# Value bias copied into PSUM by ScalarE, query and output bias as one wide product per bank, in an attention and mixture-of-experts kernel

## The chip, the cores and the metric

The kernel runs on one core of one Trainium2 chip. The metric is the time of one execution on the device in microseconds (us), median of three runs. A core has TensorE (PE; its weight loads are listed as PEld), VectorE (DVE), ScalarE (ACT), GpSimd (POOL) and SyncE (SP, which here only issues transfers). All of them run their own instruction queues in order and wait for each other by semaphores.

## The reference, cut to what matters

Input x is (2, 4096, 256) in float32. An attention layer with a residual is followed by a routed mixture of 32 experts with a residual. The change is in the attention layer, where three matrix products have a bias that differs along the free dimension:

```
x = _ln(x, ln1_w, ln1_b)
qk = _silu(x @ Wqk.T + bqk)          # 64 wide
v = _silu(x @ Wv.T + bv)             # 512 wide
...
gate = _silu(x @ Wg.T + bg)
out = gate * (qo + lo)
out = out @ Wo.T + bo                # 256 wide
```

ln1_w is folded into the weights and ln1_b into the biases, so each product needs its weights and one bias row. The lin_kv sum over a whole batch of 4096 rows divides the attention in two phases per batch: phase A makes the heads, the values and the sum, phase B the gate, the blend and the output.

## The kernel before

A batch has NB = 8 blocks of 512 rows (TB = 4 tiles of 128 rows). Blocks are numbered g = 0 to 15, and m counts the steps of a phase. `attention` writes out the order for every engine: phase A of batch 0 (`step_a`, g = 0 to 7), phase B of batch 0 (`step_b`, with the router of older blocks mixed in, LAG = 4 steps), four steps `step_both` in which phase A of blocks 8 to 11 is mixed with the tail of batch 0, then `step_a` alone for blocks 12 to 15, phase B of batch 1, a tail mixed with the shared expert, then the expert loop and a last sum. Each engine has the same step functions in the same order, so the order of work in a step is that of the code.

In PE's `step_a` a step is: `turn_x(g + 1)` (transposes), `add_kv(g - 1)`, `turn_heads(g)` (transposes of the rotated heads into bank 3 and then bank 4), `queries(g + 1)`, `values(g)`, `score_products(g)`. ScalarE's is `x_out(g + 1)`, `query_high`, `silu_u(g + 1)`, four `values(g, t)`, `sqrt_x(g + 3)`. VectorE rotates the heads of block g + 1 (`rotate`) and then does `scores(g)`. GpSimd's is `normalise(g + 2)`, `heads(g + 1)` and, in batch 1, `scatter`, which issues indirect transfers of routed rows. `turn_heads(g)` waits for `rotate(g)` ahead of both banks and for `scores(g - 1)` ahead of bank 4.

The value product alternates between banks 0 and 1: PE waits until ScalarE's silu has read the bank two tiles ago, then adds up three products per tile in the bank. The first is the bias: an all-ones 128 x 128 stationary `ones_r` times `vb_r` (zero but for two rows, the high and the low part of the bias), in float32r (one record per product in the trace, where a float32 product leaves two), 512 columns. The other two are the float32 products with the weights. The query product does the same four times per block into four 64-column pieces of one bank, with a float32 bias product `ones_f` times `qb_f`. The output product `wo_` does it twice per bank, with 256 columns of `ob_r` each.

## Time and profile before

| | |
|---|---|
| time, median of 3 runs | 1762.97 us (1762.08 to 1763.81) |
| the profiled execution's own time | 1764.51 us |
| its span, first to last instruction | 1762.7 us |
| mean granted clock of TensorE in it | 0.954 |
| busy: PE / PEld / DVE / ACT / POOL | 91% / 79% / 57% / 52% / 55% |
| products with `vb_r` (L1553) | 64 |
| products with `qb_f` (L1519) | 64 (each float32 product leaves two records: 128) |
| products with `ob_r` (L1713) | 64 |

A share of busy time is an average over all stages. Durations of single instructions overlap with their neighbours on the same engine; in the chain of waits a step stands with the time it adds, which is what sums up to the span. Line numbers (L1553) are those of the kernel before. The granted clock is 1.00 for TensorE's upper level of 2.4 GHz and 0.50 for its lower of 1.2 GHz.

### The profile page before, as it was taken

How to read it: one execution, taken by the hardware profiler on the slowest of the kernel's cores; microseconds unless marked ns; L12 is line 12 of the kernel's file. 1: busy time of each engine (PE TensorE's matmuls, PEld its weight loads, DVE VectorE, ACT ScalarE, POOL GpSimd, SP SyncE). 2: the span in 40 equal slices, each digit the busy share in tenths (PEclk: the TensorE clock that was granted, in tenths of full speed). 3: DMA queues.
4: the chain of work that ended last, by engine and by line, in shares of the span. 5: the costliest groups of instructions: out<-in, count | busy, mean ns of one | idle time of the engine just before them, and what ended most of it. 6: DMA issues, size and time to landing. Idle time of an engine off the chain costs nothing.

```text
span 1762.7 us, 30320 instructions
## 1 busy us (share of the span) xinstructions
PE 1598.8 (91%) x11005; PEld 1388.5 (79%) x11005; DVE 999.1 (57%) x3034; ACT 916.0 (52%) x1694; POOL 968.1 (55%) x730
## 2 busy tenths in 40 slices
PE   4999999978999999888889999999999999999920
PEld 4555777655556777788889999999999999999920
DVE  5453148888842467765635555555555555555547
ACT  2342355564432566755435555555555555555545
POOL 2432014766885137653545767677677767776630
PEclk8999999988999999989999999999999999999965
DMA  4233334644447245444355677776886766766566
GB/s 159 96 132 119 126 114 161 207 149 160 162 175 259 88 165 179 137 149 157 116 194 148 150 169 153 187 168 137 189 183 168 168 170 157 151 156 149 116 164 248
DMA packets 176372, 279.14 MB, mean 158 GB/s; under 512 B 38459, under 2 KB 123879, under 8 KB 170589
## 3 DMA queue, kind: packets, MB, share of 16 engines
q1 hardware_dynamic: 107088, 193.91, 33.5%
q0 software_dynamic: 63168, 73.94, 19.9%
q10 hardware_dynamic: 5968, 9.34, 1.9%
q8 instruction: 89, 1.46, 0.3%
q14 instruction: 59, 0.48, 0.1%
HBM read 144.47 MB, written 186.52 MB: 188 GB/s over the span
## 4 chain that ended last, share of the span: by engine, by line
PE 75%; DVE 10%; ACT 8%; issue 2%; DMA 2%; POOL 1%; ACTq 0%; POOLq 0%; SPq 0%; DVEq 0%
PE bank L1500 14%; PE bank L1502 14%; PE bank L1501 14%; PE bank L1555 6%; PE bank L1665 5%; PE bank L1597 5%; PE bank L1715 3%; PE bank L1532 3%; PE bank L1683 3%; DVE st L972 2%; ACT yt L962 2%; ACT row L771 1%; PE bank L1521 1%; DVE x2r L1454 1%; PE bank L1702 1%
## 5 line engine op out<-in xcount | busy, mean ns | idle before, releaser
L623 POOL DMA_INDIRECT y_d<-eo,sx x320 | 501.7, 1568 | 240.0 <-ACT eo L932 126.8
L1500 PE MATMUL bank<-eh,wh 128*128 128x256 f32 x1536 | 452.5, 295 | 0.0
L1502 PE MATMUL bank<-eh,wl 128*128 128x256 f32 x1536 | 437.0, 285 | 0.0
L1501 PE MATMUL bank<-el,wh 128*128 128x256 f32 x1536 | 436.6, 284 | 0.0
L494 POOL DMA_INDIRECT xe_d<-row,dsti x256 | 271.1, 1059 | 129.9 <-issue 73.8
L1500 PEld LDWEIGHTS bank<-eh,wh 128*128 128x128 f32 x1536 | 297.2, 193 | 0.0
L1501 PEld LDWEIGHTS bank<-el,wh 128*128 128x128 f32 x1536 | 297.1, 193 | 0.0
L1502 PEld LDWEIGHTS bank<-eh,wl 128*128 128x128 f32 x1536 | 296.2, 193 | 0.0
L1151 DVE TENSOR_TENSOR hf<-bank,sa 128x512 f32<-128x512 f32 x192 | 132.4, 690 | 191.2 <-ACT sa L728 191.2
L728 ACT ACTIVATE sa<-bank 128x512 f32<-128x512 f32 x192 | 114.6, 597 | 220.1 <-PE bank L1502 220.0
L1500 PE MATMUL bank<-wh,hh 128*128 128x256 f32 x768 | 218.8, 285 | 8.4 <-ACT ez L740 7.0
L1502 PE MATMUL bank<-wh,hl 128*128 128x256 f32 x768 | 218.5, 284 | 0.0
L1501 PE MATMUL bank<-wl,hh 128*128 128x256 f32 x768 | 218.4, 284 | 0.0
L733 ACT ACTIVATE hh<-hf 128x512 fp32r<-128x512 f32 x192 | 121.3, 632 | 171.8 <-DVE hf L1151 171.8
L1156 DVE TENSOR_TENSOR hl<-hf,hh 128x512 fp32r<-128x512 f32 x192 | 133.1, 693 | 134.0 <-ACT hh L733 134.0
L1146 DVE TENSOR_TENSOR el<-bank,eh 128x512 fp32r<-128x512 f32 x192 | 132.4, 689 | 95.9 <-ACT eh L723 95.7
L1500 PEld LDWEIGHTS bank<-wh,hh 128*128 128x128 f32 x768 | 148.6, 194 | 8.7 <-issue 7.2
L544 POOL TENSOR_TENSOR yb<-yb,w2b 128x1024 f32<-128x1024 f32 x16 | 38.6, 2412 | 212.8 <-ACT yb L771 212.7
L1501 PEld LDWEIGHTS bank<-wl,hh 128*128 128x128 f32 x768 | 148.6, 193 | 0.0
L1502 PEld LDWEIGHTS bank<-wh,hl 128*128 128x128 f32 x768 | 148.5, 193 | 0.0
L932 ACT ACTIVATE eo<-bank,sx 128x256 f32<-128x256 f32 x320 | 131.6, 462 | 1.8 <-PE bank L1502 1.8
L1555 PE MATMUL bank<-wv,xt 128*128 128x512 f32 x256 | 128.0, 624 | 0.0
(197 smaller groups left out, 2872.0 us busy)
## 6 DMA issues: line engine op xcount, KB each, us to landing
xg<-xe_d SPq DMA_DIRECT2D x160, 289.0 KB, 3.1
wld<-in_w SPq DMA_DIRECT2D x96, 256.0 KB, 4.8
vt_d<-vt SPq DMA_DIRECT2D x16, 1024.0 KB, 4.3
vt<-vt_d SPq DMA_DIRECT2D x16, 1024.0 KB, 8.0
xa<-in_x SPq DMA_DIRECT2D x16, 512.0 KB, 4.1
xt_d<-xt SPq DMA_DIRECT2D x16, 512.0 KB, 3.4
xt<-xt_d SPq DMA_DIRECT2D x16, 512.0 KB, 5.7
xb<-in_x SPq DMA_DIRECT2D x16, 512.0 KB, 5.4
```

The costliest lines, as they stand in the source:

```text
L494: pool.indirect_dma_start(xe_d, bass.IndirectOffsetOnAxis(ap=dsti[q][:, j:j + 1], axis=0), rowb[q][:, j // TOPK, :], None, bounds_check=NS ...
L623: pool.indirect_dma_start(y_d, bass.IndirectOffsetOnAxis(ap=sx[buf][:, t, 0:1], axis=0), eo[buf][:, t, :], None, bounds_check=NT - 1, oob_ ...
L728: nc.scalar.activation(sa[q][:, :, :], bank[bk][:, :].rearrange("p (k n) -> p k n", k=KD), ACT.Silu) \
L733: nc.scalar.activation(hh[q][:, :, :], hf[q][:, :, :], ACT.Copy).then_inc(a_hh, 1)
L932: ins = nc.scalar.activation(eo[buf][:, t, :], bank[6 + c % 2][:, t * D:(t + 1) * D], ACT.Copy, scale=sx[buf][:, t, 1:2].bitcast(F32))
L1146: nc.vector.tensor_tensor(el[q][:, :, :], bank[bk][:, :].rearrange("p (k n) -> p k n", k=KD), eh[q][:, :, :].bitcast(F32), ALU.subtract).t ...
L1151: nc.vector.tensor_tensor(hf[q][:, :, :], bank[bk][:, :].rearrange("p (k n) -> p k n", k=KD), sa[q][:, :, :], ALU.mult).then_inc(d_hf, 1)
L1156: nc.vector.tensor_tensor(hl[q][:, :, :], hf[q][:, :, :], hh[q][:, :, :].bitcast(F32), ALU.subtract) \
L1500: nc.tensor.matmul(dst_, ah, bh, start=start, stop=False, **kw)
L1501: nc.tensor.matmul(dst_, ah, bl, start=False, stop=False, **kw)
L1502: return nc.tensor.matmul(dst_, al, bh, start=False, stop=stop, **kw)
L1555: ins = nc.tensor.matmul(bank[t % 2][:, :], xt[g % 2][:, k, t * P:(t + 1) * P], wv[:, k, :], start=False, stop=(k == KD - 1))
```

## The change

Values: for most tiles the bias product is dropped. Instead ScalarE, right behind the silu that empties a bank, copies the 128 x 512 float32 bias tile `vb` (the same row on all partitions) into that bank, and PE's two weight products are added onto it (start=False). `laid(g, t)` says for which tiles: not the first two of block 0, and not blocks 8 to 11, in whose steps banks 0 and 1 also serve other products. That is 30 tiles of batch 0 and 16 of batch 1. PE waits for a new semaphore `a_vb` ahead of such a tile. Queries: four bias products of 64 columns become one of 256 ahead of the eight weight products. Output: two bias products of 256 columns become one of 512 per bank. `qb_f` and `ob_r` become four and two times as wide, and `vb` is kept through the attention phases. No transfer is added, removed or moved.

```diff
--- before.py
+++ after.py
@@ -106,9 +106,10 @@
         ones_b = sb("ones_b", [P, P], BF16, c1)
         wr = sb("wr", [P, KD, E], F32, c1)
         ones_r = sb("ones_r", [P, P], F32R, c1)
-        qb_f = sb("qb_f", [P, QK], F32, c1)
+        qb_f = sb("qb_f", [P, TB, QK], F32, c1)
         vb_r = sb("vb_r", [P, H], F32R, c1)
-        ob_r = sb("ob_r", [P, D], F32R, c1)
+        ob_r = sb("ob_r", [P, 2, D], F32R, c1)
+        vb = sb("vb", [P, H], F32, c1)
         ones_f = ones_r[:, :].bitcast(F32)
         gb = sb("gb", [P, KH], F32, c1)
         hit_all, hit_was = sb("hit_all", [P, E], F32, c1), sb("hit_was", [P, E], BF16, c1)
@@ -122,7 +123,7 @@
         qraw = sb("qraw", [P, KD, QK], F32, c0)
         l1w, l1b = sb("l1w", [P, KD], F32, c0), sb("l1b", [P, KD], F32, c0)
         bmat = sb("bmat", [P, KD, P], F32, c0)
-        vb, vbh, vbl = sb("vb", [P, H], F32, c0), sb("vbh", [P, H], F32R, c0), sb("vbl", [P, H], F32R, c0)
+        vbh, vbl = sb("vbh", [P, H], F32R, c0), sb("vbl", [P, H], F32R, c0)
         ob, obh, obl = sb("ob", [P, D], F32, c0), sb("obh", [P, D], F32R, c0), sb("obl", [P, D], F32R, c0)
         qb = sb("qb", [P, QK], F32, c0)
         gbi = sb("gbi", [P, KH], F32, c0)
@@ -197,7 +198,7 @@
         ld_x = sem("ld_x")
         st_xt, ld_xt, st_vt, ld_vt = ([sem(f"{n}{i}") for i in range(2)] for n in ("st_xt", "ld_xt", "st_vt", "ld_vt"))
 
-        a_sd, a_xt, a_u, a_ta, a_v, a_kvd = (sem(n) for n in ("a_sd", "a_xt", "a_u", "a_ta", "a_v", "a_kvd"))
+        a_sd, a_xt, a_u, a_ta, a_v, a_vb, a_kvd = (sem(n) for n in ("a_sd", "a_xt", "a_u", "a_ta", "a_v", "a_vb", "a_kvd"))
         d_stat, d_rs, d_prod, d_head, d_tab, d_at, d_kvl = (sem(n) for n in (
             "d_stat", "d_rs", "d_prod", "d_head", "d_tab", "d_at", "d_kvl"))
         g_xn, g_gam, g_hd = sem("g_xn"), sem("g_gam"), sem("g_hd")
@@ -275,6 +276,15 @@
             return [0 <= m - s < NB for s in range(LAG + 1)]
 
         LAST = NC - 1
+
+        def laid(g, t):
+
+            return t >= 2 if g == 0 else not NB <= g < NB + LAG
+
+        def laid_to(g, t):
+
+            return sum(laid(i // TB, i % TB) for i in range(g * TB + t + 1))
+
 
         def cols(m):
 
@@ -675,6 +685,10 @@
                 if t == 0 and g >= 2:
                     act.wait_ge(st_vt[g % 2], 16 * (g // 2))
                 nc.scalar.activation(vt[g % 2][:, t, :], bank[t % 2][:, :], ACT.Silu).then_inc(a_v, 1)
+                ng, nt = (g, t + 2) if t < 2 else (g + 1, t - 2)
+                if ng // NB == g // NB and laid(ng, nt):
+                    act.wait_ge(a_v, g * TB + (t + 1))
+                    nc.scalar.activation(bank[t % 2][:, :], vb[:, :], ACT.Copy).then_inc(a_vb, 1)
 
             def first_a(b):
                 act.wait_ge(s_dve, SET["eps"])
@@ -1047,9 +1061,9 @@
                 own.step(nc.vector.memset(eps[:, 0:1], EPS))
                 own.step(nc.vector.memset(eps[:, 1:2], EPS * EPS))
                 own.step(nc.vector.memset(ones_r[:, :].bitcast(F32), 1.0))
-                own.step(nc.vector.memset(qb_f[:, :], 0.0))
-                for z in (vb_r, ob_r, kvl):
-                    own.step(nc.vector.memset(z[:, :].bitcast(F32), 0.0))
+                own.step(nc.vector.memset(qb_f[:, :, :], 0.0))
+                for z in (vb_r[:, :], ob_r[:, :, :], kvl[:, :]):
+                    own.step(nc.vector.memset(z.bitcast(F32), 0.0))
 
                 dve.wait_ge(s_lq, 64)
                 for k in range(KD):
@@ -1073,7 +1087,7 @@
                 dve.wait_ge(s_pe, 1)
                 own.step(nc.vector.tensor_tensor(qb[:, :], bank[0][:, 0:QK], qb[:, :], ALU.add))
                 own.wait()
-                own.step(nc.vector.tensor_copy(qb_f[0:1, :], qb[0:1, :]))
+                own.step(nc.vector.tensor_copy(qb_f[0:1, :, :], qb[0:1, :].unsqueeze(1).to_broadcast([1, TB, QK])))
                 assert own.n == SET["q"]
                 dve.wait_ge(s_lv, 32)
                 for k in range(KD):
@@ -1109,9 +1123,9 @@
                 assert own.n == SET["gb"]
                 dve.wait_ge(s_act, 2)
                 own.step(nc.vector.tensor_tensor(obl[:, :], ob[:, :], obh[:, :].bitcast(F32), ALU.subtract))
-                own.step(nc.vector.tensor_copy(ob_r[0:1, :], obh[0:1, :].bitcast(F32)))
+                own.step(nc.vector.tensor_copy(ob_r[0:1, :, :], obh[0:1, :].bitcast(F32).unsqueeze(1).to_broadcast([1, 2, D])))
                 own.wait()
-                own.step(nc.vector.tensor_copy(ob_r[32:33, :], obl[32:33, :].bitcast(F32)))
+                own.step(nc.vector.tensor_copy(ob_r[32:33, :, :], obl[32:33, :].bitcast(F32).unsqueeze(1).to_broadcast([1, 2, D])))
                 dve.wait_ge(s_tl, 32)
                 own.step(nc.vector.tensor_tensor(bias_s[:, :], toep[:, :], off_block, ALU.add))
                 dve.wait_ge(s_lo, 48)
@@ -1514,12 +1528,12 @@
             def queries(g, bk):
 
                 pe.wait_ge(a_xt, g + 1)
+                nc.tensor.matmul(bank[bk][:, 0:TB * QK], ones_f, qb_f[:, :, :].rearrange("p t d -> p (t d)"), start=True,
+                                 stop=False, skip_group_check=True)
                 for t in range(TB):
-                    dst_ = bank[bk][:, t * QK:(t + 1) * QK]
-                    nc.tensor.matmul(dst_, ones_f, qb_f[:, :], start=True, stop=False)
                     for k in range(KD):
-                        ins = nc.tensor.matmul(dst_, xt[g % 2][:, k, t * P:(t + 1) * P], wq[:, k, :], start=False,
-                                               stop=(k == KD - 1))
+                        ins = nc.tensor.matmul(bank[bk][:, t * QK:(t + 1) * QK], xt[g % 2][:, k, t * P:(t + 1) * P], wq[:, k, :],
+                                               start=False, stop=(t == TB - 1 and k == KD - 1), skip_group_check=True)
                 ins.then_inc(p_u, 1)
 
             def add_kv(g):
@@ -1550,10 +1564,13 @@
                 for t in range(TB):
                     if m > 0 or t >= 2:
                         pe.wait_ge(a_v, g * TB + (t - 1))
-                    nc.tensor.matmul(bank[t % 2][:, :], ones_r[:, :], vb_r[:, :], start=True, stop=False)
+                    if laid(g, t):
+                        pe.wait_ge(a_vb, laid_to(g, t))
+                    else:
+                        nc.tensor.matmul(bank[t % 2][:, :], ones_r[:, :], vb_r[:, :], start=True, stop=False, skip_group_check=True)
                     for k in range(KD):
                         ins = nc.tensor.matmul(bank[t % 2][:, :], xt[g % 2][:, k, t * P:(t + 1) * P], wv[:, k, :], start=False,
-                                               stop=(k == KD - 1))
+                                               stop=(k == KD - 1), skip_group_check=True)
                     ins.then_inc(p_v, 1)
 
             def score_products(g):
@@ -1708,12 +1725,12 @@
                 pe.wait_ge(d_og, g * KH + KH)
                 if has_prev:
                     pe.wait_ge(a_yo, g * 2)
+                nc.tensor.matmul(bank[4 + h][:, :], ones_r[:, :], ob_r[:, :, :].rearrange("p t d -> p (t d)"), start=True, stop=False,
+                                 skip_group_check=True)
                 for t in (2 * h, 2 * h + 1):
-                    dst_ = bank[4 + h][:, (t % 2) * D:(t % 2 + 1) * D]
-                    nc.tensor.matmul(dst_, ones_r[:, :], ob_r[:, :], start=True, stop=False)
                     for k in range(KH):
-                        ins = nc.tensor.matmul(dst_, og[:, k, t * P:(t + 1) * P], wo[:, k, :], start=False,
-                                               stop=(k == KH - 1))
+                        ins = nc.tensor.matmul(bank[4 + h][:, (t % 2) * D:(t % 2 + 1) * D], og[:, k, t * P:(t + 1) * P], wo[:, k, :],
+                                               start=False, stop=(t % 2 == 1 and k == KH - 1), skip_group_check=True)
                 ins.then_inc(p_wo, 1)
 
             def count(g, bk, at_):
```

## Rows read from the trace of the kernel before

**Rows 1.** The page, busy time of each engine over the span

```profile
PE 1598.8 (91%) x11005; PEld 1388.5 (79%) x11005; DVE 999.1 (57%) x3034; ACT 916.0 (52%) x1694; POOL 968.1 (55%) x730
```

**Rows 2.** Busy time by stretch: length, then each engine, granted clock, DMA

```profile
60.00:98.00 38.00, 38.00 (x184) 23.47 (x183) 20.32 (x47) 16.27 (x24) 13.73 (x12) 1.00 0.34 125
...
478.00:538.00 60.00, 60.00 (x233) 32.13 (x232) 26.87 (x49) 17.40 (x29) 49.20 (x42) 1.00 0.53 192
```

**Rows 3.** Chain of waits, one block of phase A: start, us added, what

```profile
98.35 0.29 PE bank L1553
...
100.35 0.23 PE bank L1553
...
100.58 1.72 PE bank L1555 x4
...
112.90 0.17 PE bank L1519 x2
...
113.52 0.22 PE bank L1519 x2
...
115.53 0.29 PE bank L1553
```

**Rows 4.** Order of time, ScalarE, the same block: start, us, instruction

```profile
100.39 0.60 ACT L677 ACTIVATE vt<-bank 128x512 f32<-128x512 f32 x1 [1.62 <-PE bank L1555]
...
108.34 1.06 ACT L661 ACTIVATE xt<-bank 128x512 f32<-128x512 f32 x2
```

**Rows 5.** Chain of waits, ScalarE waiting for its own instruction before

```profile
282.26 0.03 issue
```

**Rows 6.** Groups over the whole span, ScalarE: busy us, mean ns, idle before

```profile
L733 ACT ACTIVATE hh<-hf 128x512 fp32r<-128x512 f32 x192 | 121.3, 632 | 171.8 <-DVE hf L1151 171.8
...
L728 ACT ACT_TABLE_LOAD x8 | 10.3, 1283 | 0.1
```

**Rows 7.** Order of time, weight loads of TensorE, the block of rows 3

```profile
99.76 0.19 PEld L1553 LDWEIGHTS bank<-vb_r,ones_r 128*128 128x128 f32 x1 [0.24 <-issue]
```

**Rows 8.** Chain of waits, output product in phase B

```profile
190.08 0.12 PE bank L1713
```

**Rows 9.** Order of time, GpSimd, heads of block 15

```profile
511.26 0.97 POOL L494 DMA_INDIRECT xe_d<-row,dsti  x1 [0.30 <-issue]
...
512.91 2.35 POOL L515 TENSOR_TENSOR hd<-u,gam 128x1024 f32<-128x1024 f32 x1 [0.68 <-ACT u L669]
```

**Rows 10.** Order of time, VectorE, scores of blocks 13 and 14

```profile
506.38 0.69 DVE L1043 SCALAR_TENSOR_TENSOR at<-at 128x512 f32<-128x512 f32 x1
...
522.45 0.69 DVE L1043 SCALAR_TENSOR_TENSOR at<-at 128x512 f32<-128x512 f32 x1
```

**Rows 11.** Chain of waits, `turn_heads` of blocks 14 and 15

```profile
508.76 1.02 PE bank L1543 x8
...
524.91 1.02 PE bank L1543 x8
```

**Rows 12.** Chain of waits, bias products of `queries(1)`

```profile
39.54 0.32 PE bank L1519 x2
...
40.72 0.43 PE bank L1519 x2
```

**Rows 13.** Order of time, VectorE, setup

```profile
7.25 0.36 DVE L1056 COPY bmat<-l1b 128x128 f32<-128x128 f32 x2 [4.76 <-DMA l1w<-in_ln_w]
...
32.05 0.67 DVE L1102 CAST vb_r<-vbh 1x512 fp32r<-1x512 f32 x1
...
37.84 0.28 DVE L1112 CAST ob_r<-obh 1x256 fp32r<-1x256 f32 x1
```

**Rows 14.** Order of time, TensorE, value products behind idle time

```profile
364.58 0.50 PE L1553 MATMUL bank<-vb_r,ones_r 128*128 128x512 f32 x1 [2.36 <-ACT vt L677]
...
364.91 1.88 PE L1555 MATMUL bank<-wv,xt 128*128 128x512 f32 x4
...
440.42 3.62 PE L1555 MATMUL bank<-wv,xt 128*128 128x512 f32 x4
```

## The prediction

> **What bounds the kernel now.** I read the page first and then went to the stages that the change touches. Over the whole span PE is the busiest engine and ScalarE has half of its time free [rows 1], but that is an average, and the value products run only in phase A. So the second view is the busy time by stretch: in the steady part of phase A of both batches PE is busy all of the time at the upper clock, while ScalarE is busy for 16.3 of 38.0 us and 17.4 of 60.0 us [rows 2]. The third is the chain of waits through one block of phase A. From 98.35 to 115.53 us, where the same step comes again, it holds PE steps only, so a block costs what PE adds up to, 17.2 us, and an instruction taken from PE there is worth its whole step [rows 3]. The fourth is ScalarE's order of time in the same block: a silu stands behind 1.62 us of waiting for PE [rows 4]. The last 70 us, the expert loop and phase B lie outside the change, but for the output bias. The stretch from 256 to 440 us goes through VectorE, ScalarE and GpSimd for most of its length (a step of it is in [rows 5]), so there a shorter product on PE is worth nothing to first order.
>
> **Value bias, what goes.** In the chain a value tile is one bias step of 0.23 us and 1.72 us for its weight products (four records of 0.43). The first tile of a block shows 0.29: 0.06 of it is the change from the short query products, which the next product will show instead [rows 3]. 46 tiles lose their bias. All of them lie where PE sets the pace: tiles 2 and 3 of block 0, all of blocks 1 to 7 and of 12 to 15. 46 x 0.23 = 10.6 us.
>
> **Value bias, what comes.** ScalarE gets 46 copies of 128 x 512. No row has ScalarE writing PSUM. The nearest are its read of a bank, 0.60 us [rows 4], and its copy within SBUF, 0.63 [rows 6]; I take 0.63. Below it the difference is worth nothing, as the copy is hidden. As the far end above I take a copy that pays a table load of 1.28 us too, 1.91 in all. Here is the cover. Tile 0's products end at 100.35, where tile 1's bias begins; its silu starts 0.04 later, at 100.39, and takes 0.60 [rows 3, 4]. The copy waits for it; a ScalarE instruction that waits for its own predecessor starts 0.03 later [rows 5]. So the bank is ready 0.04 + 0.60 + 0.03 + 0.63 = 1.30 us after the tile's end. PE meanwhile has 1.72 us of the other bank's products. Taking off 0.04 for the signal and 0.19 for the weight load that would stand behind the wait (such a load takes 0.19 [rows 7], which I count whole), the copy may take 1.72 - 0.67 - 0.04 - 0.19 = 0.82 us before PE waits. Margin 0.19 us: thin, but the same in every block. Beyond 0.82 the block loses the excess once, since a late tile 2 makes tile 3's start late by the same amount. Tiles 0 and 1 of the next block were laid a half block earlier. The stall cost I take is 0; at 1.91 it would be 1.09 x 12 blocks = 13.1 us.
>
> The Trainium skill, "ScalarE: Activation LUTs", section "Step-by-step: what each stage is for", says that ScalarE reaches PSUM with less latency than SBUF as a destination. By it the copy would take less than 0.60 and the margin would be over 0.22 us, with the same sum and a smaller chance for a stall; no row of the kernel before shows such a write.
>
> **What stands behind the new instructions.** On ScalarE the copy for tile 3 delays the next `x_out` by 0.63 at most. That starts at 108.34 and takes 1.06 [rows 4]; the queries that need it start at 112.90 [rows 3], a slack of 3.5 us. On PE the second semaphore wait has only the tile's own products behind it; `wo_`, which also waits for two, shows no more than its product's 0.12 [rows 8]. I take 0.
>
> **Query bias.** Four bias steps, 0.17 + 3 x 0.22 = 0.83 us [rows 3], become one product of 256 columns: two records at half of the 0.43 that 512 columns take, 0.43 us. The 64-column ones pay per instruction rather than per column. Saving 0.40 per call. On the chain are the calls for blocks 2 to 7 and 12 to 15, so 10 x 0.40 = 4.0. The call for block 1 runs at the lower clock: 0.32 + 3 x 0.43 = 1.61 [rows 12] against 2 x 0.43 = 0.86, but what follows then also runs earlier, still slow, so I count 0.5 of 0.75. Together 4.5 us.
>
> **Output bias.** Two products of 0.12 [rows 8] become one of 512 columns at 0.23: 0.01 less per bank, 0 in the sum; between -0.3 and +0.3 us over 32 banks.
>
> **Setup.** The wider memsets run ahead of 7.25 us, where VectorE had stood idle for 4.8. The two `ob_r` copies go from 0.28 to 0.67 (what one partition of 512 takes) [rows 13] and push VectorE by 0.8 us near 38 us, while PE goes on to `queries(1)` at 39.54 [rows 12] and to the first values, which want nothing of them. 0.
>
> **What gets late next.** With blocks of 15.9 us instead of 17.2 I followed GpSimd and VectorE. In batch 0 nothing comes near. In batch 1 GpSimd also issues scatters and is busy for 49.2 of 60.0 us [rows 2]. It was free at 512.23 and waited 0.68 for u of block 15 [rows 9]. Counted from block 13's u, PE reaches u of block 15 earlier by two blocks of values and two query calls, 2 x 0.92 + 2 x 0.40 = 2.64; GpSimd can follow by 0.66 only. VectorE's scores of block 14, behind it in order, end at 523.14 [rows 10] and will end at 522.5; the second half of `turn_heads(15)`, which waits for them, stood at 524.91 + 0.51 = 525.42 [rows 11] and moves up by 2.64 + 0.92 to 521.86. Stall 0.6. One block earlier the scores end at 507.07, and `turn_heads(14)`'s second half moves from 509.27 by 2.24 to 507.03: 0.1 with the signal. So 0.7 is given back.
>
> **Sum.** 10.6 + 4.5 - 0.7 = 14.4 us. The profiled execution took 1764.51 us with a span of 1762.7; the span would become 1748.3. I take the same difference from the median of 1762.97: 1748.6 us.
>
> **Rivals.**
> - PE waits for the copy. Place: tiles 2 and 3. It needs a copy over 0.82 us. At twice 0.63 = 1.26 each of 12 blocks loses 0.44, 5.3 us: 1753.9. At 1.91 the gain is 1.3 us, no measurable change. Against it: the rows of this size show 0.60 and 0.63 [rows 4, 6]. Chance 0.12, of which 0.04 no change.
> - Other engines keep batch 1's pace. For: GpSimd's 49.2 of 60 us. If all of batch 1's gain goes (16 x 0.23 + 4 x 0.40 = 5.3, of which 0.7 is already given back), 1753.2. Against: the waits above come to 0.7. Chance 0.08.
> - More than forecast: the 0.06 at first tiles goes too (0.7), and the queries of blocks 8 to 10, which partly run at the lower clock, shorten the mixed steps (0.75 each, 2.3): 1745.6. Against: the chain there leaves PE. Chance 0.05.
> - Slower, by ScalarE's tables: if Copy and Silu needed different tables, each pair would cost 0.60 + 0.63 + 2 x 1.28 = 3.8 us. Tile 3 would start 6.35 us after tile 0's end and end at 8.07, where it ended at 3 x 1.95 = 5.85: 2.2 x 12 = 27 lost, less 4.5: 1785. It decides from one load per tile. Against: 192 copies alternate with silus in the expert stage for 8 loads [rows 6]. Chance 0.01.
> - Slower, by the clock: if small waits per tile brought PE to the lower clock for the value products, as after the long idle time at 440.42, where four records take 3.6 us instead of 1.88 [rows 14], each block would lose 4 x 1.7 = 6.9 and 12 blocks 82: some 1831; from 15 of the 82 on it ends slower than before. It needs stalls first. Against: behind an idle time of 2.36 us at 364.58 the next products ran at full speed [rows 14]. Chance 0.04. The Trainium skill, "TensorE: Matmul & The Clock Gate", section "A second HAM failure mode: psum-queue depth-cycling", tells of just this: small idles between product groups that cycle through banks keep switching the clock. By it the time would lie on this rival's side; the steady stretches here, which cycle through two banks, show 1.00 [rows 2].
>
> **Numbers.** The forecast has 0.70, its own range is 1746.5 to 1751. The range over the cases is 1745 to 1754; outside are the slower two, a copy over 1.26 and the far ends. A change of 0.2% (3.5 us) is about what a measurement can tell. Faster 0.91, same 0.04, slower 0.05.
>
> **What would show it.** No rows for `vb_r` in steady blocks, 18 in all; 16 for `qb_f` (32 records) at 0.21 each in the chain; a ScalarE copy of 0.55 to 0.7 between silus; chain steps of 1.72 following each other with nothing between them; blocks of 15.9 us; a short wait for VectorE near 520 us. A gap on PE ahead of tiles 2 and 3, a clock below 1.00 from 60 to 175 us or table loads among the copies would make it wrong.

## The result and the profile after

The changed kernel takes 1743.24 us (median of 4 runs, 1743.01 to 1744.91), the kernel before, run beside it, 1762.53 (4 runs, 1759.15 to 1763.81). The ratio is 0.9896, 95% interval 0.9878 to 0.9913: 19.3 us less, where 14.4 were forecast. The time lies 3.3 us below the forecast's own range (1746.5 to 1751) and 1.8 us below the range over its cases (1745 to 1754). Two more series of the changed kernel gave 1744.46 and 1743.43. Single executions lie between 1742.0 and 1744.9, but for 1749.05 and 1749.14; those of the kernel before between 1759 and 1766. The profiled execution took 1744.91 us with a span of 1743.1.

The page, busy time of each engine (compare [rows 1]), and the busy time of two stretches, columns as in [rows 2]; the second holds the same work as 478 to 538 us did:

```profile
PE 1580.2 (91%) x10831; PEld 1368.3 (78%) x10831; DVE 998.9 (57%) x3034; ACT 943.6 (54%) x1740; POOL 968.2 (56%) x730
```

```profile
60.00:98.00 38.00, 38.00 (x154) 20.79 (x154) 20.59 (x55) 22.49 (x37) 18.47 (x14) 1.00 0.32 121
458.00:518.00 60.00, 58.17 (x242) 31.04 (x241) 30.47 (x71) 27.98 (x46) 50.97 (x45) 1.00 0.53 191
```

PE has 18.6 us less to do, ScalarE 27.6 more. The clock is 1.00 in both stretches. In the first PE is still never idle; in the second it is idle for 1.8 us, where it had not been [rows 2].

The chain of waits through a block of phase A (compare [rows 3]):

```profile
76.75 6.92 PE bank L1572 x16
83.67 1.09 PE bank L1579 x8
84.75 1.02 PE bank L1525 x8
85.78 3.58 PE bank L1546 x8
89.35 1.02 PE bank L1557 x8
90.38 0.43 PE bank L1531 x2
90.81 1.73 PE bank L1535 x16
92.55 1.77 PE bank L1572 x4
```

Nothing but PE stands here. The four value tiles follow each other in 6.92 us instead of 0.29 + 3 x 0.23 + 4 x 1.72 = 7.86, and the query bias is one step of 0.43. A block takes 92.55 - 76.75 = 15.80 us instead of 17.18: 1.38 less, where 0.92 + 0.40 = 1.32 were forecast.

ScalarE's order of time in the same block (compare [rows 4]), and its copies as a group (compare [rows 6]; busy us, mean ns, idle before):

```profile
78.56 0.60 ACT L687 ACTIVATE vt<-bank 128x512 f32<-128x512 f32 x1 [1.39 <-PE bank L1572]
79.19 0.60 ACT L691 ACTIVATE bank<-vb 128x512 f32<-128x512 f32 x1
80.27 0.60 ACT L687 ACTIVATE vt<-bank 128x512 f32<-128x512 f32 x1 [0.48 <-PE bank L1572]
80.90 0.60 ACT L691 ACTIVATE bank<-vb 128x512 f32<-128x512 f32 x1
...
86.45 1.06 ACT L671 ACTIVATE xt<-bank 128x512 f32<-128x512 f32 x2
```

```profile
L691 ACT ACTIVATE bank<-vb 128x512 f32<-128x512 f32 x46 | 27.7, 602 | 1.5
```

The copy takes 0.60 us, starts 0.03 after the silu ends, needs no table load, and ScalarE has 0.48 us left before the next tile's products end.

Where the 19.6 us between the two profiled spans came from, read off by laying both traces beside each other at the ScalarE instruction that makes u of a block, and at the first piece of the output of batch 1 (GpSimd's `yb`):

| stretch | forecast | after minus before |
|---|---|---|
| start to u of block 2 (64.02, now 60.99) | -1.4 | -3.03 |
| to u of block 7 (149.93, now 139.97), five blocks | -6.6 | -6.93 |
| to u of block 8 (358.46, now 346.73) | -1.8 | -1.77 |
| to u of block 11 (438.91, now 425.49) | 0 | -1.69 |
| to the output of batch 1 (576.06, now 557.77) | -4.6 | -4.87 |
| to the end | 0 | -1.3 |

Most of the excess lies in the first, the fourth and the last line. In the first, the clock rises earlier. The busy time by stretch, before and then after (the number behind POOL's is the granted clock):

```profile
48.00:49.00 1.00, 1.00 (x3) 0.61 (x2) 0.00 (x0) 0.46 (x1) 1.00 (x1) 0.50 0.00 0
49.00:50.00 1.00, 1.00 (x3) 0.44 (x3) 0.13 (x1) 0.14 (x1) 0.83 (x1) 1.00 0.00 0
```

```profile
45.00:46.00 1.00, 1.00 (x2) 0.34 (x1) 0.00 (x0) 0.00 (x0) 1.00 (x1) 0.57 0.00 0
46.00:47.00 1.00, 1.00 (x4) 0.57 (x3) 0.00 (x0) 0.28 (x1) 0.92 (x2) 1.00 0.00 0
```

In the fourth, a wait of ScalarE for the landing of a scatter has gone. Its order of time, before and then after:

```profile
434.90 2.07 ACT L771 ACTIVATE row<-x2b,nm_b,rs_b 128x256 f32<-128x256 f32 x4 [4.89 <-DMA xe_d<-row,dsti]
```

```profile
421.49 2.07 ACT L785 ACTIVATE row<-x2b,nm_b,rs_b 128x256 f32<-128x256 f32 x4 [3.21 <-DVE nm_b L998]
```

The last line lies in the expert stage, which the change does not touch. There PE's one wait for the first rows of an expert (`xg`) was 6.4 us before and 4.8 after. This stretch differs from execution to execution: 1186.6 to 1186.8 us in three profiles of the kernel before (one with a spare tile, see below), 1185.3, 1185.5 and 1186.2 in three of the changed kernel, 1187.8 and 1189.1 in two with the query bias alone.

In batch 1 up to the output the total is near the forecast, but two differences hide in it. The trace before has a fall of the clock that the one after lacks (before: 0.50 from 459 to 462 us):

```profile
459.00:460.00 1.00, 1.00 (x2) 0.49 (x2) 0.89 (x6) 0.00 (x0) 1.00 (x1) 0.50 0.32 39
```

And PE's idle times there are 1.83 us in sum, not 0.7. PE's order of time, after:

```profile
491.76 0.66 PE L1557 MATMUL bank<-cst,hr 128*128 128x128 f32 x4 [0.74 <-DVE at L1057]
506.47 0.66 PE L1557 MATMUL bank<-cst,hr 128*128 128x128 f32 x4 [0.30 <-DVE hr L1028]
507.92 0.66 PE L1557 MATMUL bank<-cst,hr 128*128 128x128 f32 x4 [0.79 <-DVE at L1057]
```

### The profile page after: what moved, and what is told of

Read it like the earlier page. It is cut to its first block, busy times and chain, and to the rows that moved or that the text cites. A ratio compares the mean times of both kernels' runs of the same rounds, so it can differ in the third digit from the quotient of the medians.

```text
span 1743.1 us, 30064 instructions
## 1 busy us (share of the span) xinstructions
PE 1580.2 (91%) x10831; PEld 1368.3 (78%) x10831; DVE 998.9 (57%) x3034; ACT 943.6 (54%) x1740; POOL 968.2 (56%) x730
## 4 chain that ended last, share of the span: by engine, by line
PE 73%; DVE 11%; ACT 8%; issue 3%; POOL 3%; DMA 2%; POOLq 0%; SPq 0%; ACTq 0%; DVEq 0%
PE bank L1514 15%; PE bank L1516 15%; PE bank L1515 15%; PE bank L1682 5%; PE bank L1572 5%; PE bank L1614 5%; PE bank L1732 3%; PE bank L1700 3%; PE bank L1546 2%; DVE st L986 2%; ACT yt L976 2%; ACT row L785 1%; DVE x2r L1468 1%; PE bank L1719 1%; ACT yn L785 1%
## 5 line engine op out<-in xcount | busy, mean ns | idle before, releaser
L1682 PE MATMUL bank<-xt,wg 128*128 128x512 f32 x256 | 122.3, 601 | 5.4 <-ACT gsb L780 5.4
```

The source lines that it names most:

```text
L1682: ins = nc.tensor.matmul(bank[c % 2][:, :], wg[:, k, c * P:(c + 1) * P], xt[g % 2][:, k, :], start=(k == 0), stop=(k == KD - 1))
```

## The experiments

Each kernel ran beside the kernel before on its chip; ratios are to that. Labels of theories are those of each expectation.

### The kernel before, once more

> The kernel before once more, unchanged. The profiles of before and after differ in three places that my sum did not hold: TensorE's clock rises 3 us sooner in the first block, a fall of the clock between 458.9 and 462 us is gone, and ScalarE waits 1.7 us less for the rows' scatter near 430 us. Theory A, these differ from execution to execution of one kernel: this profile will lack at least one of the three or have it at another place, and the span will differ by 1 to 4 us from 1762.7. Theory B, the change makes them: all three stand here as in the first profile, span 1762.7 within 0.5.

1763.82 us (10 runs) beside 1762.54 (21 runs), ratio 1.0004 (0.9995 to 1.0013). The landing wait is there again, 4.79 us at 435.17, and so is the fall of the clock. u of block 2 starts at 63.78 us. All three differences stand here as in the first profile, which is what theory B expected; but a later profile of the changed kernel has the landing wait and the fall too, so that they cannot mark the kernel before alone.

### One part alone

Values alone, queries alone and output alone are the kernel before with one of these, and the tile that it reads:

```
-                    nc.tensor.matmul(bank[t % 2][:, :], ones_r[:, :], vb_r[:, :], start=True, stop=False)
+                    if laid(g, t):
+                        pe.wait_ge(a_vb, laid_to(g, t))
...
-                    nc.tensor.matmul(dst_, ones_f, qb_f[:, :], start=True, stop=False)
+                nc.tensor.matmul(bank[bk][:, 0:TB * QK], ones_f, qb_f[:, :, :].rearrange("p t d -> p (t d)"), start=True,
...
-                    nc.tensor.matmul(dst_, ones_r[:, :], ob_r[:, :], start=True, stop=False)
+                nc.tensor.matmul(bank[4 + h][:, :], ones_r[:, :], ob_r[:, :, :].rearrange("p t d -> p (t d)"), start=True, stop=False,
```

> Only the value bias goes to ScalarE; query and output bias as before. By the terms of the sum: 46 tiles at 0.23 us is 10.6 us less, hardly anything given back in batch 1 (GpSimd has 0.8 us more room than with the wide queries), so 10 to 10.6 us less than before. If the clock's earlier rise in the first block belongs to the wide query product, it is absent here and TensorE reaches the upper clock near 49 us; if it is chance or belongs to the values, it can stand here too.

> Only the four query bias products become one. By the sum: 10 calls at 0.40 and 0.5 for block 1, 4.5 us less than before (4.6 to 5.1 with the 0.06 at the first products). Rival, the denser product also brings the clock up 3 us sooner in the first block (1.5 us) and removes the fall near 459 us (1.6 us): then 7 to 8 us less, with both seen in the profile.

> Only the output bias becomes one 512-column product per bank. By the sum 0, between -0.3 and +0.3 us. Rival: the eight products behind a bias product lose or gain a weight load each, which would show as 0.1 us per bank, 3 us over all, in phase B of both batches.

| | median us | against before | ratio (95%) | u of block 2 to 7 |
|---|---|---|---|---|
| values | 1750.05 | -12.5 | 0.9927 (0.9914 to 0.9941) | 5 x 0.92 less |
| queries | 1754.92 | -7.6 | 0.9953 (0.9939 to 0.9966) | 5 x 0.47 less |
| output | 1760.81 | -1.7 | 0.9987 (0.9978 to 0.9997) | 0 |

Values per block are as forecast, but the median is 12.5 us lower where 10 to 10.6 were expected; the output's is 1.7 lower where at most 0.3 was, and that of the queries lies where the rival put it. The queries save 0.47 a block instead of 0.40, and the chain of waits of queries alone shows where the 0.07 lies:

```profile
92.93 0.43 PE bank L1517 x2
93.36 1.73 PE bank L1521 x16
95.09 0.28 PE bank L1553
```

The 16 records of weight products take 1.73 us in one piece, where the chain of values alone has four pieces of 0.45, some 1.80 in sum, between the narrow bias products:

```profile
93.66 0.22 PE bank L1533 x2
93.88 0.45 PE bank L1535 x4
```

The first bias product of the values still takes 0.28 behind the wide query product, so the rival's 0.06 "from the change from the short query products" was not there; as much was to be had in the query's weight products. All three kernels lack the landing wait. For the output alone that is the whole of its gain in batch 0: from u of block 2 to that of block 10 its trace lies within 0.03 us of the one before, at u of block 11 it is 1.72 earlier, and at u of block 15, with no fall of the clock either, 2.97. In phase B a bank's products take 0.23 + 3.45 = 3.68 instead of 2 x (0.12 + 1.73) = 3.70 ([rows 8] has the 0.12), and nothing came of it.

### Two and four copies per tile

With four copies it is range(3) and a factor of 3.

```
                 act.wait_ge(a_v, g * TB + (t + 1))
+                for j in range(1):
+                    nc.scalar.activation(bank[t % 2][:, :], vb[:, :], ACT.Copy).then_inc(a_more, 1)
+                    act.wait_ge(a_more, 1 * (laid_to(ng, nt) - 1) + j + 1)
                 nc.scalar.activation(bank[t % 2][:, :], vb[:, :], ACT.Copy).then_inc(a_vb, 1)
```

> The changed kernel with each of the 46 ScalarE copies done twice in a row, the second waiting for the first, so the bank is ready 0.63 us later. In the profile of the changed kernel the copy takes 0.60 and ScalarE then idles 0.48 before the next silu. By the limit of 0.82 us in the prediction, 1.23 us of copying stalls tiles 2 by 0.4 us per block: 12 blocks, 4.9 us, of which up to 1.6 is in blocks where TensorE waits for GpSimd's chain anyway: 1746.5 to 1748.1. Rival, the copy is not near any limit (the weight load is not held up by the wait and the limit is 1.0): 1745.5 or less.

> The same with four copies in a row, 2.5 us per tile. ScalarE needs 3.1 us per tile against 1.72 on TensorE: tile 2 stalls by 1.5 and tile 3 by 1.4 us, 2.9 to 3.1 per block and 35 us over 12 blocks, 1776 to 1779, slower than before. Rival, ScalarE's later work (the copies of the transposed x, add_kv's wait for the last silu) is held up too and each block costs more, over 1785.

Two copies: 1752.08 us, ratio 0.9937 (0.9920 to 0.9954); some 8 us more than with one. Four: 1785.21 us, ratio 1.0126 (1.0102 to 1.0151). Two cost some 4 us more than the higher of the two ranges expected, four lie 6 us above the first and at the edge of the second. The chain of waits with two copies:

```profile
78.27 1.79 PE bank L1575 x4
80.05 0.02 issue
80.08 0.61 ACT vt L687
80.68 0.02 issue
80.70 0.61 ACT bank L692
81.32 0.02 issue
81.34 0.61 ACT bank L694
81.95 0.14 issue
82.08 3.73 PE bank L1575 x8
```

From tile 0's end at 80.05 the bank is ready at 82.08, 2.03 us later; with a copy of 0.61 less it would be 1.4, and the products of tile 1 take 1.72. So the margin of the changed kernel is about 0.3 us, an estimate from this chain: the copy could last some 0.9 us (0.61 in the chain + 0.3), against the 0.82 of the prediction. What stands behind the copy is 0.14 us, not 0.04 + 0.19: the weight load does not add its length. And a late bank costs more than its wait. PE waits for 0.33,

```profile
82.08 3.73 PE L1575 MATMUL bank<-wv,xt 128*128 128x512 f32 x8 [0.33 <-ACT bank L694]
```

but the first tile behind the wait also takes longer than 1.72 (3.73 for the two), and a block takes 0.63 more than with one copy. With four copies a block takes 3.35 more, and PE waits twice in it, 1.59 and 1.09: "the block loses the excess once" fails, since ScalarE, with five instructions of 0.6 per tile, sets the pace itself.

### No copy

The 46 tiles get no value bias at all: no copy, and `start=(laid(g, t) and k == 0)` in the first weight product. It was run twice.

> The changed kernel without the 46 copies and without their semaphore: those tiles get no value bias at all, the first weight product starts the bank (the output differs from the reference's by that bias). If the copies are wholly hidden, the time is that of the changed kernel, 1743.2 within 1 us. If the second wait or the copy costs anything per tile, it is lower: 0.05 us per tile would be 2.3 us less.

> The kernel without the copies once more (46 tiles get no value bias), now on the same chip as the changed kernel. Its TensorE steps of phase A were the changed kernel's to 0.3 us, but it took 1748.5. Theory B, the same 5 us apart here too. Theory A, chance or the chip: the two medians are within 1.5 us.

First run 1748.52 us, ratio 0.9919 (0.9904 to 0.9935): slower than with the copies, which no cost of a copy explains. Second 1744.87, 0.9898 (0.9882 to 0.9914), where the changed kernel had 1744.46 on the same chip. A block of phase A in the second (the same step one block later):

```profile
76.49 6.92 PE bank L1566 x16
...
92.29 6.92 PE bank L1566 x16
```

15.80 us, as with the copies: they are hidden whole. The first run's profile has the landing wait again (4.76 us at 423.28). It is 1.9 us behind that of the changed kernel at the output of batch 1 (559.63 against 557.77) and 4.0 us at the end. What separates the two runs is thus not in the code. They ran on different chips, so chance and the chip both remain, and two series of one kernel can lie some 4 us apart.

### A spare tile

The landing wait might hang on the place of `ob_r` and what follows it in memory. The kernel before, and the changed one, with one more tile that nothing uses:

```
+        sb("spare", [P, D], F32R, c1)
```

> The kernel before with one unused tile of 128 x 256 float32 allocated behind the output bias row, so that all later tiles of the attention phases lie 1 KB further on, as in the run with only the output bias widened. No instruction differs. Theory, the place of the tiles decides how long the scatter of block 3's rows takes to land and so whether ScalarE waits for it near 434 us: then the 1.7 us wait is gone, the clock does not fall near 459 us, and the time is that of the output-only run, 1 to 2 us less than before. Rival, the wider product did it, or executions differ by chance: the time is before's within 0.5 us.

> The changed kernel once more. Its ledger against the kernel before held four amounts that are not terms of my sum: the clock's rise in block 0 and no fall near 459 us (3.1 us together), no wait for the landing of a scatter near 430 us (1.7), and 2.2 us less waiting for the first loads of expert rows near 900 us. The kernel without the copies, whose TensorE steps in phase A are the same, had the last two back and was 5 us slower on another chip. Theory A, these amounts vary with the execution: the runs here spread over 4 us or more and the profile lacks one of the gains. Theory B, each built kernel has its own: 1743 to 1745 with a spread under 2 us as the first time, while the kernel without copies stays at 1748.

> The changed kernel with one unused tile of 1 KB per partition, so that later tiles move and nothing else differs. Theory B in its form 'where tiles and code lie': the time may move by 1 to 5 us with the same chain in steady blocks of 15.80 us. Theory A or no effect of place: the same median as the changed kernel run beside it, within 0.5 us.

Before with the tile: 1762.86, ratio 1.0001 (0.9992 to 1.0010), the wait still there (4.79 at 433.43). Changed: 1744.46 without the tile, 1745.35 with it, both 0.9904. The layout has no effect that these runs could tell. The executions of the changed kernel spread over 6.5 us, as theory A wanted, but its profile lacks none of the gains. In both profiles here the clock rose earlier still, and u of block 2 started at 58.37 and 58.53.

### Scatters and slot operations moved

In step 14 and 15 GpSimd is what PE waits for in the end, so the scatters of steps 13 and 14 went to step 15:

```
-                if g >= NB:
-                    scatter(3 + m // 2, m % 2 * HALF_SC, (m % 2 + 1) * HALF_SC)
+                if g >= NB and m == NB - 1:
+                    scatter(5, HALF_SC, ALL_SC)
+                    scatter(6, 0, ALL_SC)
+                elif g >= NB and m == LAG:
+                    scatter(5, 0, HALF_SC)
```

> The changed kernel with the 16 scatters that GpSimd issues in the steps of blocks 13 and 14 moved behind the last heads, to the step of block 15. In the changed kernel GpSimd's chain makes TensorE wait 0.8 us ahead of the second half of turn_heads(14) and 0.3 + 0.8 us at turn_heads(15), about 1.9 us with the 0.06s. Theory, these stalls go and the later scatters still end by 554 us, ahead of weigh_rows at 558: 1.8 to 2.3 us less than the changed kernel. Rival, the 51 us of scatters in a row run into weigh_rows(8) or into the transfers of phase B: nothing gained or up to 3 us lost.

1743.73 us, 0.9893 (0.9878 to 0.9908), beside 1744.46 for the changed kernel: 0.7 us, where 1.8 to 2.3 were expected, and no gain that can be told from none. Its profile fell on the slowest execution, 1748.71, and shows how such a one comes about. VectorE, then GpSimd, then PE, in order of time:

```profile
461.16 4.76 DVE L1274 TENSOR_TENSOR slot<-slot,hit 128x128 f32<-128x128 f32 x1
...
466.46 1.77 DVE L1281 TENSOR_SCALAR dsti<-top_s 128x16 int32<-128x16 f32 x1
```

```profile
461.30 2.15 POOL L515 TENSOR_SCALAR xn<-xa,rs_a,nm_a 128x256 f32<-128x256 f32 x4
463.43 2.34 POOL L525 TENSOR_TENSOR hd<-u,gam 128x1024 f32<-128x1024 f32 x1
465.84 2.35 POOL L530 TENSOR_TENSOR hd<-hd,bet 128x1024 f32<-128x1024 f32 x1
```

```profile
469.47 1.70 PE L1582 MATMUL bank<-qqt,kkt 64*128 64x128 f32 x8 [1.80 <-DVE kkt L1042]
473.00 5.49 PE L1549 MATMUL bank<-vt,hr 128*64 128x512 f32 x8
```

A VectorE operation that elsewhere takes 0.28 us lasts 4.76, until 465.92, 0.15 after GpSimd's second row (463.43 + 2.34) ends. Another behind it, `dsti`, lasts 1.77 instead of 0.37, until 468.23, 0.04 after GpSimd's third row ends. The evictions behind both are late, PE idles for 1.80 us, and its next products run at the lower clock (5.49 us where such eight take 3.58). The Trainium skill, "SBUF — State Buffer", section "SBUF: two separate sides", says that VectorE and GpSimd share a port pair as an exclusive lock, held for the whole instruction, and that a VectorE operation with two SBUF inputs takes part in it. This trace agrees in so far as the slot operation has two such inputs and ends behind GpSimd's; but it was held up over five GpSimd instructions in a row (four in the first row, one in the second), and its own recorded start is 0.14 us ahead of the first of them. Profiles of five other kernels, the changed one's second among them, have the same stretch at the same place (4.75 to 4.77). In one of them, no copy in its second run, PE then idled as long (1.78 us at 468.26), and the clock fell from 468 to 475 us as it did here from 469 to 476; that execution took 1747.32 us, the slowest of its four. In the other four PE waited 0.52 us or less there.

The next series put VectorE's slot operations of step 12 behind the evictions they stood ahead of, alone and with the later scatters, beside the changed kernel again:

```
-                if g == NB + LAG:
-                    slots(NB - 1, 2, TB * E)
...
+                if g == NB + LAG:
+                    slots(NB - 1, 2, TB * E)
```

> The changed kernel a third time, beside the two below. Both theories: 1743 to 1745.5 us, single executions up to 1749.

> The changed kernel with VectorE's slot operations of the router in step 12 put behind the two products' evictions they stood ahead of. Theory A (the occasional slow execution comes from a slot operation that takes 4.8 us instead of 0.3 while GpSimd works on a tensor, and TensorE then idles and falls in clock): with the slot operations later nothing of TensorE's waits behind them; no execution above 1746 and a median 0 to 2 us below the changed kernel. Theory B (the stretched operation is hidden wherever it stands): within 0.5 us of the changed kernel, single executions up to 1749 as before.

> The changed kernel with both: the slot operations of step 12 later, and the scatters of steps 13 and 14 moved to step 15. Theory A: the two waits that the changed kernel shows near 507 us (0.30 and 0.79) and the one near 492 us (0.74) go as well, 1741 to 1743 us. Theory B (what is saved there is given back at the first rows of the experts, which wait for a scatter): within 0.5 us of the changed kernel.

1743.43, 1743.98 and 1743.63 us; ratios 0.9899, 0.9897 and 0.9896, each with some 0.0014 either way. With both moved, the stretch of the three waits has none left, PE is busy for all of 440 to 520 us (the changed kernel of this series, then both moved):

```profile
440.00:520.00 80.00, 77.57 (x298) 39.98 (x298) 43.85 (x127) 36.61 (x59) 68.27 (x60) 0.98 0.52 190
```

```profile
440.00:520.00 80.00, 80.00 (x328) 43.05 (x327) 50.10 (x130) 38.74 (x63) 60.70 (x55) 1.00 0.52 186
```

and the profile is 2.3 us ahead at the output of batch 1. PE then waits 6.5 us instead of 5.1 for the first rows of an expert, and at the end 1.8 is left, 1742.40 us against 1744.16 for the profiled executions. The medians do not show it. So theory A holds for the waits and theory B for the time. Neither kernel with the slot operations later had an execution over 1745.3, where the changed kernel has had 2 of 14 at 1749; with 8 executions that can be chance. No version tried beats the changed kernel by what can be measured.

### Queries alone, once more

> The kernel before with the query bias alone as one wide product per bank, a second time. Theory A (the wide product brings the clock's first rise forward, beside its own saving of 0.46 us per block): the half-clock part of block 0 ends before 47 us and the ScalarE instruction that makes u of block 2 starts before 62.5 us, where kernels with narrow query products had it at 62.7 to 64.0; the median lies 7 to 8 us below the kernel before, as in the first run of it. Theory B (chance of the execution): u of block 2 starts at 63 us or later and the median lies 4.5 to 6 us below.

1755.55 us, ratio 0.9962 (0.9949 to 0.9975), 6.6 us below before. The clock again:

```profile
46.00:47.00 1.00, 1.00 (x4) 0.51 (x3) 0.00 (x0) 0.16 (x1) 0.92 (x2) 0.99 0.00 0
```

u of block 2 starts at 61.56 us, 61.70 in the first run. Theory A holds for the trace; its median of 7 to 8 us below before does not, nor does the 4.5 to 6 of theory B, as 6.6 lies between. In the first run's profile the granted clock reads 1.00 all through block 0, although the 16 weight products of `queries(1)` take 3.51 us in both, at 0.50 in the second; so there, and in the profiles of two copies, no copy (first run) and the later scatters, the row does not show the rise, and the place of u has to stand for it. Over all profiles, the five of kernels with narrow query products (before twice, output, spare tile, values) had u of block 2 at 64.02, 63.78, 64.00, 62.69 and 63.18; of those with wide ones queries alone had the two above, and the nine with the whole change or a variant of it that leaves this stretch as it is had it between 58.37 and 61.43.

## Why the prediction was right or wrong

**The mechanism held.** 18 rows of `vb_r` products are left, 32 records of `qb_f`, the copy takes 0.60 us between silus without a table load, value tiles follow each other at 1.72, the clock is 1.00 from 60 to 175 us. A steady block shows that the parts add up: 0.92 + 0.47 = 1.39 us for 1.38. The medians show it less well: 12.5 + 7.6 = 20.1, or 19.1 with the second run of the queries, for 19.3, but each of the two lacks the landing wait and so counts that gain once more, and the output alone has another 1.7.

**Value bias, 10.6.** Right: 0.92 a block. The rival of a stall by the copy is refuted for one copy and proven for two, from a copy of some 0.9 us on. The copy took 602 ns, so the prediction's side estimate of less than 0.60 is not borne out; the margin is wider than 0.19 because 0.14 us stand behind the copy where 0.23 were counted, and because the copy took 0.60 and not 0.63. The price of a stall was too small, 0.44 forecast for a block at 1.26 and 0.63 measured. Where ScalarE becomes the pace, the excess comes back per tile.

**Query bias, 4.5.** This is the term that was mis-sized. For the ten calls at the upper clock it is 0.47 instead of 0.40, since the weight products between narrow bias products took 0.45 for four and take 0.43: 0.7 us in all. The larger miss is "The call for block 1 runs at the lower clock ... so I count 0.5 of 0.75". In the chain of waits of the changed kernel it is one step of 0.85 instead of 1.61, as forecast:

```profile
39.26 0.85 PE bank L1531 x2
```

But then the clock rises 3 us earlier too. The forecast for u of block 2 was 1.4 earlier; it was 3.0 earlier in this profile and 3.9 on the mean of nine against the mean of four (59.7 against 63.6). I had only spread the same slow stretch over less work, and did not ask whether its end would move. Narrow kernels scatter by 1.3 us there, so the 1.7 to 2.6 us of the miss that lie here have that uncertainty. How much of them the wide product made is not settled: alone it brings u of block 2 to 61.6, 2.0 earlier than the mean of four where 0.9 was forecast, some 1.1 of excess. The other part comes from the five profiles in which the clock rose at 41 us, and the cause of that is open.

**What gets late next, 0.7.** The place was right, the size not: 1.83 us, at `turn_heads(14)` 0.74 instead of 0.1 and at `turn_heads(15)` 1.09 instead of 0.6. The failed step is "counted from block 13's u". Before, GpSimd stood idle for 1.42 us at that point; after, u of block 13 is made at 462.07 and GpSimd starts on it 1.67 us later, where it was 0.47 before: it is 1.2 us late, from then on without idle time between its operations but those of the issues. The anchor had to be the last place where GpSimd still waits after the change, not before it.

```profile
478.55 2.35 POOL L515 TENSOR_TENSOR hd<-u,gam 128x1024 f32<-128x1024 f32 x1 [1.42 <-ACT u L669]
```

```profile
461.60 2.17 POOL L515 TENSOR_SCALAR xn<-xa,rs_a,nm_a 128x256 f32<-128x256 f32 x4
463.74 2.34 POOL L525 TENSOR_TENSOR hd<-u,gam 128x1024 f32<-128x1024 f32 x1
```

**The base.** The difference was taken from one profile, and that one holds the landing wait and the fall of the clock, as all three profiles of the kernel before do, one of them with the spare tile. The trace of the output bias alone, without both, was 2.97 us ahead at u of block 15. Of the other 15 profiles nine lack the wait, three have it in part and three whole (no copy, two copies, the changed kernel's third). The fall goes with the wait: it stands 20 to 24 us behind it, right after u of block 12, in five of the six profiles that have the wait whole (not with two copies) and in none of the other twelve. From u of block 8 to that of block 15 the three profiles of before took 153.1 to 154.0 us and the output alone 151.0, so wait and fall cost 2.0 to 3.0 there. In the changed kernel they cost less: its third profile, with both, took 149.4, the two without them 147.9 and 149.4. So the 4.4 us that the forecast from the pooled medians (1762.5 and 1743.7, 18.8 less) lacks are made up of 0.7 from the query's weight products, 1.7 to 2.6 from the clock in block 0, -1.1 from the larger stalls, and up to 3.0 from a wait and a fall that the changed kernel mostly avoids. This is an account of the miss from single profiles, not a measured split. What makes the wait likelier in the kernel before stays open, and with it the 1.7 us of the output bias alone, whose interval of 0.9978 to 0.9997 only just leaves out no change.

**Output bias and setup, 0.** Right in the traces: 0.02 a bank, and the two `ob_r` copies took 0.41 instead of the 0.67 that I took, with nothing waiting for them.

**The rival of more than forecast.** Its 1745.6 came nearest, but not for its reasons. The 0.06 was not there, and the wide queries gave nothing in the mixed steps: from u of block 8 to that of block 11 queries alone and output alone both took 78.75 us.

**The clock rival.** Nothing of it came with the copies. Two per tile brought the small idle times that it wanted, and four brought 2.7 us of them per block, with losses of 0.63 and 3.35 per block, not 6.9, and a granted clock of 1.00 from 60 to 160 us. In two profiles the lower clock did follow an idle time, of 1.78 and 1.80 us, once each behind VectorE's late evictions.

## What to carry to other kernels

A bias row that costs a matrix product in every tile can be laid into the bank by an engine that stands idle there, if silu, copy and 0.14 us fit into the other bank's products; measure the margin by doubling the copy. Where a stretch runs at the lower clock, ask whether less work in it also ends it earlier, and count both. When blocks get shorter, follow the next busiest engine from the place where it last waits after the change, and take the gain from several profiles, since one can hold 2 to 5 us that are not the kernel's.

## What the runs showed of the hardware

- ScalarE's copy of 128 x 512 float32 from SBUF to a bank takes 602 ns on average, as its silu from a bank to SBUF does (0.60), and 30 ns less than its copy within SBUF to float32r (632 [rows 6]).
- The cast that writes `ob_r` on one partition takes 0.28 us for 256 elements [rows 13] and 0.41 us for 512 where its source is one row read twice; that of `vb_r`, a plain 512, took 0.67 [rows 13].
- A VectorE operation of 0.28 us lasted 4.76 beside five GpSimd instructions in a row, with its end 0.15 us behind theirs.
- In block 0 the clock rose between 47 and 49 us with narrow query products, and at 46 or between 40 and 42 us with wide ones. The last is seen in five of the nine profiles of the changed kernel and its variants; the changed kernel's third, busy time by stretch:

```profile
41.00:42.00 1.00, 1.00 (x9) 1.00 (x9) 1.00 (x4) 0.00 (x0) 0.00 (x0) 0.82 0.00 0
```

What decides between 46 and 41 was not found.
